# When ScalarE splits the next group's inputs and VectorE takes the row statistics in a feed-forward stage

## The edit

TensorE's transposes and VectorE's scaling stay behind blocks 0, 2, 4 and 6. ScalarE's copies of a scaled tile (`prepare` of the scalar program, with the normalisation of the tile two further on for the first two) move behind the GELU of blocks 1, 3, 5 and 7. VectorE's statistics, in layer 0 alone, move from behind blocks 1, 3, 5, 7 to behind 3, 5, 7, 8.

```diff
         FIRST, EXTRA = 4, 2
         PREP = (0, 2, 4, 6)
-        STAT = (1, 3, 5, 7)
+        SPLIT = (1, 3, 5, 7)
+        STAT = (3, 5, 7, 8)
...
             @block.scalar
...
                             act.activation(hid[:, m % 3, :], hp[m % 3][:, :], ACT.Gelu_apprx_tanh, bias=res["b1"][:, l, m:m + 1]).then_inc(s["gelu"], 1)
-                        if within(i, NG) and m in PREP:
-                            prepare(i, u, PREP.index(m))
+                        if within(i, NG) and m in SPLIT:
+                            prepare(i, u, SPLIT.index(m))
```

## The program it belongs to

```python
# scale, shift and gate come from the conditioning vector, one row per sequence
h = layernorm(x) * (1 + scale_mlp) + shift_mlp        # mean and variance over 288 channels
mlp = gelu(h @ W_fc1 + b_fc1, approximate=True) @ W_fc2 + b_fc2   # 288 -> 1152 -> 288
x = x + gate_mlp * mlp
```

## The kernel as it stood

| | |
|---|---|
| median of 3 runs | 2303.6 us (2294.66 to 2306.4) |
| the profiled execution | 2303.66 us, span 2301.9 us |
| granted TensorE clock, mean | 0.979 of full speed |
| TensorE matmul busy | 2180.1 us (95%) |
| VectorE busy | 1610.2 us (70%) |
| ScalarE busy | 1346.2 us (58%) |
| GpSimd busy | 927.9 us (40%) |
| matmul `mg_yp` L1327, idle before it | 20.4 us, of which 18.2 us ended by `mg_upd` L1222 |

### Its profile

How to read it: one execution, slowest core, us unless ns; L and a number is a source line. 1 busy time by engine, 2 the same in 40 slices (tenths; PEclk the granted TensorE clock), 3 DMA queues, 4 the chain that set the end, 5 groups by cost and what they waited for, 6 DMA issues and landing times. The chain is left out here.

```text
span 2301.9 us, 68105 instructions
## 1 busy us (share of the span) xinstructions
PE 2180.1 (95%) x23831; PEld 1945.6 (85%) x23831; DVE 1610.2 (70%) x3615; ACT 1346.2 (58%) x3104; POOL 927.9 (40%) x1956
## 2 busy tenths in 40 slices
PE   8699999999969999999969999999998899999998
PEld 4489999999958888888867999999997788888887
DVE  6388888888856767767765777777776565666664
ACT  1498888888853333333328878888885434333332
POOL 3267777777732333333331333333332222232221
PEclk9899999999989999999989999999998899999999
DMA  8100000000010000000120000000000101111111
GB/s 266 63 25 19 20 20 17 20 20 17 21 27 11 22 21 21 11 20 21 44 62 7 21 16 18 18 16 17 18 18 18 33 22 42 41 41 41 41 27 45
DMA packets 64135, 72.88 MB, mean 32 GB/s; under 512 B 6986, under 2 KB 62366, under 8 KB 64032
## 3 DMA queue, kind: packets, MB, share of 16 engines
q1 hardware_dynamic: 63456, 70.91, 10.9%
q10 hardware_dynamic: 576, 0.59, 0.1%
HBM read 60.56 MB, written 10.91 MB: 31 GB/s over the span
## 5 line engine op out<-in xcount | busy, mean ns | idle before, releaser
L1327 PE MATMUL mg_yp<-w_hi,mg_h_hi 128*128 128x288 f32 x1152 | 346.1, 300 | 20.4 <-DVE mg_upd L1222 18.2
L1233 DVE CAST mg_h_hi<-mg_hid 128x512 fp32r<-128x512 f32 x288 | 133.5, 464 | 315.0 <-ACT mg_hid L1296 295.8
L1281 ACT ACTIVATE mg_x_hi<-mg_xs 128x256 fp32r<-128x256 f32 x128 | 53.5, 418 | 503.8 <-DVE mg_xs L170 503.8
L1329 PE MATMUL mg_yp<-w_hi,mg_h_lo 128*128 128x288 f32 x1152 | 340.4, 296 | 0.0
L1328 PE MATMUL mg_yp<-w_lo,mg_h_hi 128*128 128x288 f32 x1152 | 339.5, 295 | 0.0
L1159 POOL TENSOR_TENSOR mg_x_lo<-mg_xs,mg_x_hi 128x256 fp32r<-128x256 f32 x128 | 94.4, 738 | 462.7 <-ACT mg_x_rest L1283 462.7
L1327 PEld LDWEIGHTS mg_yp<-w_hi,mg_h_hi 128*128 128x128 f32 x1152 | 217.1, 188 | 53.3 <-DVE mg_upd L1222 27.8
L1296 ACT ACTIVATE mg_hid<-mg_hp,b 128x512 f32<-128x512 f32 x288 | 189.2, 682 | 124.7 <-PE mg_hp L1318 123.2
L1312 PE MATMUL mg_hp<-mg_x_hi,w_hi 128*128 128x512 f32 x576 | 238.7, 414 | 4.5 <-ACT mg_x_rest L1283 4.5
L1313 PE MATMUL mg_hp<-mg_x_hi,w_lo 128*128 128x512 f32 x576 | 227.2, 394 | 0.0
L187 POOL TENSOR_TENSOR rs<-ve,mhalf 128x1 f32 (+1 forms) x192 | 140.7, 733 | 211.6 <-DVE ve L181 200.7
(11 more groups left out here) (180 smaller groups left out, 5740.4 us busy)
## 6 DMA issues: line engine op xcount, KB each, us to landing
at_gate<-gate SPq DMA_DIRECT2D x256, 72.0 KB, 2.6
mg_gate<-gate SPq DMA_DIRECT2D x64, 288.0 KB, 4.2
x<-in_x SPq DMA_DIRECT2D x8, 1152.0 KB, 13.6
out_x<-x SPq DMA_DIRECT2D x16, 576.0 KB, 5.1
mod_wm<-in_mod_w SPq DMA_DIRECT2D x4, 864.0 KB
w_lo_raw<-in_fc_w SPq DMA_DIRECT2D x6, 432.0 KB, 5.2
w_lo_raw<-in_fc_w SPq DMA_DIRECT2D x4, 576.0 KB, 4.2
wqkv_rest<-qkv_rows SPq DMA_DIRECT2D x128, 6.8 KB
```

The costliest lines, as they stand in the source:

```text
L1327: pe.matmul(dst, h_hi[:, r, cols], w2_hi[:, m, :], start=(m == 0), stop=False)
L1329: last = pe.matmul(dst, h_lo[:, r, cols], w2_hi[:, m, :], start=False, stop=(m == MT - 1))
```

## Measured

The edit saved 1.2% of the run time.

The changed kernel took 2274.58 us (median of 6 runs, 2267.63 to 2280.44) against 2302.53 us before (6 runs, 2294.66 to 2306.4): ratio 0.9881, 95% interval 0.9853 to 0.9909, 28.0 us less. The profiled execution took 2279.93 us, its span is 2278.1 us.

The account below looks back on a forecast made before the run. TensorE was taken to bound the feed-forward parts. From 2302.53 us, about 20 us of waits (16.3 idle, 4.4 drain) would go and about 5 us of new waits come: 2288 us predicted, range 2276 to 2301.

Parts of the forecast that it names:

- the mechanism: Feed-forward groups: ScalarE's copies behind block 0 delay block 1's GELU and the first add; moved, the GELU starts 1.0 us sooner.
- the price of the waits: TensorE in both feed-forward layers: 16.3 us of idle time plus 4.4 us of pipeline drain, about 20 us saved.
- the wait for the first add: TensorE's second product waiting for VectorE's first add into mg_upd: 9.5 us in layer 0, 6.8 in layer 1, 26 waits.
- the drain that the prediction had: Each TensorE wait also drains the matmul pipeline: 0.17 us by 26 waits, 4.4 us.
- The group that the forecast had looked at closely: Group around 714.85 to 718.72 us, whose TensorE wait of 0.23 us, and the mean of 0.63, should go.
- The new wait: Layer 0: TensorE waiting for GpSimd's last low part behind two factors, 0.2 to 0.4 us in 16 groups, about 5 us.
- the chain: Layer 0, from block 7's first product: GELU, splits, statistics, factors, low parts; together 5.7 us, level with TensorE's need.
- VectorE's earlier start on block 2: Statistics leaving block 1 let VectorE reach block 2's split about 1 us sooner.
- The forecast's slow case: GpSimd's chain 1.5 us late in every group of layer 0: 24 us lost against 20 saved, 2308 us.

## Afterwards

### Why the prediction was right in direction and wrong in size

**The main cause, shown.** ScalarE's copy of the next group's first tile stood behind block 0's GELU and waited there for VectorE; the GELU of block 1 behind it came late, VectorE's first add into the finished group came late, and TensorE, which bounds this stage, stood still in every group. With only that tile's copies moved behind block 1 (and the normalisation that stands behind them) and everything else as before, the kernel took 2272.11 us against 2302.88 (ratio 0.9858), a group fell from about 31.9 to 30.27 us in layer 0 and from 31.22 to 30.25 in layer 1, and TensorE's waits in the steady groups were gone. That part of the prediction, the mechanism, held.

**The step that failed: the price of the waits.** The prediction added the idle times that the profile shows, 16.3 us in 26 waits, and 0.17 us each for a pipeline that drains, 20 us in all, and said that the wait for the first add was the only gap of weight. With the copies alone moved, 33.8 us of waiting went, by the starts of the matmuls before the change against those of the same matmuls after that move.
- By the starts of the matmuls, a wait shown as 0.53 us cost 0.80: the wait's matmul came 0.70 us late, and the next another 0.10. The first step, 0.17 us above the idle time, is the drain that the prediction had; the 0.10 us of the next matmul it left out. The Trainium skill, "Perfetto Trace Analysis", section "Tensor Engine Instruction (MATMUL, LD_WEIGHTS)", says that a matmul's end is estimated and not observed; the trace agrees, since the idle time counted from that end falls short of what the starts show.
- The waits for the first add were 28 with 18.2 us of idle time, not 26 with 16.3: layer 0's feed-forward part runs on to about 1187 us, past the end of the stretch that was read, with waits of 1.01 and 0.88 us at 1100.4 and 1132.3. By the starts the 28 cost 25.6 us.
- There was a second delay in each group, three blocks later, for the split of block 3: shown as 0.16 us or as nothing, it cost 0.45 us in layer 0 and 0.2 in layer 1 by the starts, 8.2 us in all. The same late copy was its cause: with that tile's copies alone moved it is gone too, as the groups of 30.27 and 30.25 us show. The prediction put it at nothing.
- So a steady group of layer 0 had 1.6 us to give and one of layer 1 had 0.97. The group that the forecast had looked at closely was layer 0's first of this kind, with a wait of 0.23 us and 31.02 us to the next; from the third on they take 31.8 to 32.2.

**The new wait was foreseen and also under-priced.** The prediction put GpSimd's last low part, behind two factors and late statistics, level with TensorE's need and allowed 0.2 to 0.4 us a group in 16 groups, 5 us. The trace shows 0.30 us of idle time, and by the starts 0.57 us, in 12 groups (3.6 us of idle time in all): 6.8 us. With GpSimd making the low parts before the factors the wait went and layer 0 fell from 30.83 to 30.25 us. TensorE's need came 5.7 us behind block 7's first product, as summed; the chain took about 6.1. In it the second half of the low part ran for 0.78 us beside VectorE's low split, where the sum had 0.53 and where it takes 0.45 with VectorE idle; whether the wait would stand without this slowing was not tested.

**What the statistics' move was worth: less than nothing.** The prediction counted VectorE's earlier start on block 2 as a help. With the copies moved and the statistics left behind blocks 1, 3, 5, 7 the kernel took 2266.34 us (0.9853), with groups of 30.25 us in both layers, against 30.83 in layer 0 of the change. The change's second half only brought the wait for GpSimd. Where the other copies stay, it does worse: with the first tile's copies alone moved, the statistics' move turned 2272.11 us into 2333.73, and TensorE waited about 3 us a group of layer 0 for the last low part.

**The forecast's slow case was real, elsewhere.** It let GpSimd's chain run 1.5 us late in each group, for 24 us. It does not in the changed kernel; but with the statistics moved and the copies left, the wait was mostly over 3 us and the kernel took 2365.53 us (1.0262), the lower clock behind most of these waits included.

**The sum, put right.** The waits for the first add gave 25.6 us and the second delay 8.2, 33.8 together, where the forecast had 20; the new wait took back 12 x 0.57 = 6.8, where it had 5. That leaves 27.0 us; the medians differ by 28.0, and their interval reaches from 21 to 34. From the first add of layer 0 to the last of layer 1, by the two traces (starts):

```profile
L1222 DVE TENSOR_TENSOR mg_upd<-mg_yp,mg_b x128: 443/446/458, 718.1 to 2292.8; 128x288 f32<-128x288 f32 x128
```

```profile
L1223 DVE TENSOR_TENSOR mg_upd<-mg_yp,mg_b x128: 446/449/457, 720.9 to 2269.1; 128x288 f32<-128x288 f32 x128
```

2292.8 - 718.1 = 1574.7 us before (the first line), 2269.1 - 720.9 = 1548.2 after: 26.5 us less. With the copies moved and the statistics left, that stretch is 1539.7 us (717.0 to 2256.7), 35.0 less than before. These differences also hold the stretch from the last group of layer 0 to the first of layer 1, which took 639.6 to 644.5 us in the eight traces, so 2 or 3 us of them can be chance. The spans differ by 23.8 us only, because the profiled run after entered layer 0's feed-forward part 3.9 us later (at 673.1 us, not 669.2); the change touches nothing ahead of that, and why was not looked into.

### What to carry to other kernels

On an engine that works in order, an instruction that has to wait for another engine holds back everything behind it: put the preparation of the next tile behind the step by which its input is surely ready, here one GELU later, and ask what stands behind it. Price a wait by the starts of the matmuls around it against the undisturbed rhythm, not by the idle time listed; and look for delays that the list doesn't show. Two moves made together can hide that one of them costs: here the second half of the change took back about 7 us of the first half's gain. Nor can a move be priced apart from the rest: the first tile's copies moved alone gained 31 us with the statistics at their old place, and with the statistics moved too the kernel was 33 us slower than before.

### What the runs showed of the hardware

- A stand of TensorE can cost twice. With the first tile's copies and the statistics moved, TensorE stood for 1.9 to 3.4 us once in each of 14 groups of layer 0, and with 12 of these stands the granted clock fell to 0.50 (1.2 of 2.4 GHz). Behind one of 3.13 us it stayed there for some 6.3 us, with matmuls of 288 columns starting 0.24 us apart in place of 0.13; behind one of 3.04 us it stayed at 1.00. Behind the 0.30 us of the change it stayed at 1.00. The Trainium skill, "TensorE: Matmul & The Clock Gate", Part 1, describes these two levels and an idle engine falling to the lower one; the trace agrees.
- GpSimd and VectorE can slow each other when they run together. After the change VectorE's low split took 0.69 us wherever GpSimd stood still and up to 1.25 where GpSimd ran; its mean rose from 746 to 790 ns, and that of GpSimd's low part from 738 to 821 ns. The cast in front of the split, which reads one tensor, also went from 0.43 us to as much as 1.03. That costs nothing while TensorE has work, but one such meeting stands in the chain that TensorE waits for in layer 0. The Trainium skill, "GPSIMD Engine Reference", Specifications, says that GpSimd shares its SBUF interfaces with VectorE and contends with VectorE instructions of two SBUF inputs; the trace agrees, since the split's subtraction is one.
